# A 64-row seventh tile of pairs, a regrouped head, and the fans' last rows on ScalarE's queue

### Which function is being tuned?

```python
e = stack([tbl_f[ids[:, f]] for f in range(39)], axis=1)          # 512 x 39 x 16
h1 = einsum('bfd,bqd,hfq->bhd', e, e,  W0)                        # W0: 128 x 39 x 39
h2 = einsum('bfd,bqd,hfq->bhd', e, h1, W1)                        # W1: 128 x 39 x 128
z  = sum(concatenate([h1, h2], axis=1), axis=2)                   # 512 x 256
h  = relu(concatenate([z, dense_ctx], axis=1) @ W_top1 + b_top1)  # 272 -> 512
h  = relu(h @ W_top2 + b_top2)                                    # 512 -> 256
y  = h @ W_top3                                                   # 256 -> 1
```

### What does the change do?

The seventh tile of pairs has 64 rows instead of 78. To make that possible, each fan gets its own list of rotations and the first and sixth tiles grow to 128 and 120 rows, with 11 and 3 last rows of the fans. The seventh tile's products are formed by two VectorE instructions, the columns of one group of a couple on partitions 0 to 63 and those of the other on 64 to 127, and TensorE multiplies the two halves into two different banks. ScalarE copies out layer 1 by couples of banks. In the head, VectorE marks the rows of both batch tiles before it selects; small constants move from VectorE to ScalarE; five lookups of the second batch tile, not three, come before the turning; the sum of the layer-1 weights comes later; the layer-2 weights are loaded in two parts; and the warming instructions are matmuls, 14 and 4, instead of transposes, 12 and 8. The fans' last rows are two more transfers per step, on SyncE's queue in steps 1 to 3 and on ScalarE's queue from step 4 (the fifth) on. The hunks that the text speaks of (ACT is ScalarE's queue, SP SyncE's):

```diff
-FANS = (9, 21)
-TILES = ((0, 0, 3), (0, 1, 3), (0, 2, 3), (0, 3, 3), (1, 3, 3), (1, 2, 3), (1, 1, 2))
+FANS = ((2, 18, 19, 28), (3, 14, 17, 11))
+MORE = (11, 3)
+HALF = P // 2
+TILES = ((0, 0, ROWS + MORE[0]), (0, 1, ROWS), (0, 2, ROWS), (0, 3, ROWS), (1, 3, ROWS), (1, 0, ROWS + MORE[1]), (1, 1, HALF))
 NT = len(TILES)
+NF = NT - 1
...
-TURNED = PLAIN[-1] + ROWS
+TURNED = P
...
-LOOK_EARLY = 3
-LOOK_MORE = (3, 4, 5)
-LOOK_LAST = (2, 2, 6)
-SELECT_LATE = {(1, 6): (3, 4), (2, 6): (5,), (3, 0): (6,)}
-WARM = (12, 8)
-PLAIN_ACT = {1: (3,), 2: (1, 2, 3), 3: (1, 2, 3)}
-def gram_at(s):
-    return 3 if s == 1 else 1
+LOOK_EARLY = 5
+LOOK_MORE = (5, 6)
+SELECT_LATE = {(1, NT - 1): LOOK_MORE}
+WARM = (14, 4)
+PLAIN_ACT = {2: (1, 2, 3), 3: (1, 2, 3)}
+MORE_ACT = 4
+W1_EARLY = 20
+def grams_at(s):
+    if s % CHUNKS == 0 or s == 1:
+        return {}
+    return {1: 0, 3: 1} if s == 2 else {1: s - 1}
...
-        ROUNDS = (T, L[0], Z, L[1])
+        ROUNDS = (L[0], L[1], T, Z)
...
+        def couple(s, p):
+            if p == 0:
+                return layer_banks
+            return tower_banks if s % CHUNKS else gram_banks
...
+        def half_pairs(s, h):
+            return pairs[h * HALF:(h + 1) * HALF, pair_slot(s, NF), 0:2 * P]
...
-            sp.dma_start(w1_t[:], w1).then_inc(w1_in, 16)
+            sp.dma_start(w1_t[:, 0:W1_EARLY, :], w1[:, 0:W1_EARLY, :]).then_inc(w1_in, 16)
+            sp.wait_ge(x_landed[0], 16 * LARGE)
+            sp.dma_start(w1_t[:, W1_EARLY:FIELDS, :], w1[:, W1_EARLY:FIELDS, :]).then_inc(w1_in, 16)
...
-                    for j in range(BLOCKS):
-                        first = FANS[fan] + j
-                        sp.dma_start(fan_stack(fan, s, slice(j * FIELDS, (j + 1) * FIELDS)),
-                                     turned_cols(t, c, slice(first, first + FIELDS))
+                    for j, first in enumerate(FANS[fan]):
+                        if j == BLOCKS and s >= MORE_ACT:
+                            continue
+                        n = FIELDS if j < BLOCKS else MORE[fan]
+                        sp.dma_start(fan_stack(fan, s, slice(j * FIELDS, j * FIELDS + n)),
+                                     turned_cols(t, c, slice(first, first + n))
...
+            def make_picks():
...
+            def make_ones():
...
+            def load_more(s):
+                t, c = divmod(s, CHUNKS)
+                act.wait_ge(x_kept, kept_act(t))
+                act.wait_ge(x_kept_dve, kept_dve(t))
+                act.wait_ge(pair_formed, NT * (s - 1))
+                for fan in range(len(FANS)):
+                    act.dma_start(fan_stack(fan, s, slice(ROWS, ROWS + MORE[fan])),
+                                  turned_cols(t, c, slice(FANS[fan][BLOCKS], FANS[fan][BLOCKS] + MORE[fan]))
+                                  ).then_inc(stack_in[s % 2][len(PLAIN) - 1 + fan], 16)
...
-            def keep_rows(s):
-                act.wait_ge(tile_used, NT * (s + 1))
-                if s == 0:
-                    for g in range(GROUPS):
-                        last = nc.scalar.activation(h1_rows[:, 0, g, :], SIDE[g][:, 0:P], ACT.Copy)
-                    last.then_inc(rows_kept, 1)
+            def keep_rows(s, p):
+                act.wait_ge(rows_done, 2 * s + p + 1)
+                if s >= 2 and p == 0:
+                    act.wait_ge(gram_done, s - 1)
+                if s == 0 and p == 0:
+                    nc.scalar.activation(h1_rows[:, 0, 0, :], SIDE[0][:, 0:P], ACT.Copy)
+                    nc.scalar.activation(h1_rows[:, 0, 1, :], SIDE[1][:, 0:P], ACT.Copy).then_inc(rows_kept, 1)
                     return
-                if s >= 2:
-                    act.wait_ge(gram_done, s - 1)
-                nc.scalar.activation(h1_rows[:, s % 2, :, :], L[s % 2][:].rearrange("p (g q) -> p g q", q=HID),
-                                     ACT.Copy).then_inc(rows_kept, 1)
+                nc.scalar.activation(h1_rows[:, s % 2, 2 * p:2 * p + 2, :], couple(s, p)[:, 0:2, 0:P], ACT.Copy
+                                     ).then_inc(rows_kept, 1)
...
+            make_picks()
+            make_ones()
...
-                        keep_rows(s - 1)
+                        if s == 1:
+                            keep_rows(0, 0)
+                        keep_rows(s - 1, 1)
                     if s == 1 and g in COLS0_AT:
                         keep_xdiag(0, COLS0_AT.index(g))
-                    if c and g == gram_at(s):
-                        keep_gram(s - 1)
+                    if g in grams_at(s):
+                        keep_gram(grams_at(s)[g])
...
+                    if s and g == 2:
+                        keep_rows(s, 0)
+                        if c < 2 and s + 2 >= MORE_ACT:
+                            load_more(s + 2)
...
-                    keep_rows(s)
+                    keep_rows(s, 1)
                     if t + 1 < BTILES:
                         for r in ROUNDS_ACT:
                             keep_turned(t + 1, r)
+                        load_more(s + 1)
...
+                        load_more(s + 2)
...
-                at = pair_at(s, n)
-                if at >= PAIR_RING:
-                    dve.wait_ge(tile_used, at - PAIR_RING + 1)
-                nc.vector.tensor_tensor(pairs[0:rows, pair_slot(s, n), :], plain_stack(plain, s, slice(0, rows)),
-                                        other, ALU.mult).then_inc(pair_formed, 1)
+                if s >= 2 and n < NF:
+                    dve.wait_ge(tile_used, NF * (s - 2) + n + 1)
+                elif s >= 2:
+                    dve.wait_ge(rows_done, 2 * (s - 1))
+                one = plain_stack(plain, s, slice(0, rows))
+                if n < NF:
+                    nc.vector.tensor_tensor(pairs[0:rows, pair_slot(s, n), :], one, other, ALU.mult
+                                            ).then_inc(pair_formed, 1)
+                    return
+                for h in range(2):
+                    last = nc.vector.tensor_tensor(half_pairs(s, h).rearrange("r (p q) -> r p q", q=P),
+                                                   one.rearrange("r (p h q) -> r p h q", h=2, q=P)[:, :, h, :],
+                                                   other.rearrange("r (p h q) -> r p h q", h=2, q=P)[:, :, h, :], ALU.mult)
+                last.then_inc(pair_formed, 1)
...
-            for i in range(NS):
-                mark_rows(0, i)
-            dve.wait_ge(own_done, 1)
-            for slot in range(2):
-                for b in range(SHARE):
-                    nc.vector.tensor_copy(x_diag[:, slot, :, FIELDS, b],
-                                          own[:, b:b + 1].to_broadcast([P, CHUNKS * GROUPS])).then_inc(ones_done, 1)
-            for i in range(2):
-                nc.vector.tensor_copy(ident_twice[:, i * FIELDS:(i + 1) * FIELDS], ident[0:FIELDS, 0:FIELDS]
-                                      ).then_inc(ident_doubled, 1)
-            dve.wait_ge(ident_doubled, 2)
-            for fan in range(len(FANS)):
-                first = ident_twice[:, FANS[fan]:FANS[fan] + 1]
-                window = bass.AP(tensor=first.tensor, offset=first.offset,
-                                 ap=[list(first.ap[0]), [1, BLOCKS], [1, FIELDS]])
-                nc.vector.tensor_copy(fan_pick[:, fan, :].rearrange("p (j f) -> p j f", f=FIELDS), window
-                                      ).then_inc(fan_picked, 1)
-            for plain in range(1, len(PLAIN)):
-                first = ident_twice[:, PLAIN[plain]:PLAIN[plain] + 1]
-                window = bass.AP(tensor=first.tensor, offset=first.offset,
-                                 ap=[list(first.ap[0]), [0, BLOCKS], [1, FIELDS]])
-                nc.vector.tensor_copy(plain_pick[:, plain - 1, :].rearrange("p (j f) -> p j f", f=FIELDS), window
-                                      ).then_inc(fan_picked, 1)
+            for t in range(LOOK_TILES):
+                for i in range(NS):
+                    mark_rows(t, i)
             for l in range(NL):
                 select(0, l)
-            for i in range(NS):
-                mark_rows(1, i)
-            dve.wait_ge(w0_in, 32)
-            nc.vector.tensor_tensor(w0_t[0:ROWS, :, :], w0_a, w0_b, ALU.add).then_inc(w0_kept, 1)
             for l in range(LOOK_EARLY):
                 select(1, l)
             repeat_fields(0)
+            dve.wait_ge(w0_in, 32)
+            nc.vector.tensor_tensor(w0_t[:], w0_a, w0_b, ALU.add).then_inc(w0_kept, 1)
...
+            def last_tile(s, p, out):
+                for h in range(2):
+                    rows = slice(h * HALF, (h + 1) * HALF)
+                    last = nc.tensor.matmul(out[h], half_pairs(s, h)[:, p * P:(p + 1) * P], w0_t[rows, NF, :],
+                                            start=False, stop=True)
+                last.then_inc(rows_done, 1)
...
+                for n in range(NF):
+                    rows = TILES[n][2]
                     pe.wait_ge(pair_formed, n + 1)
                     for g in range(GROUPS):
```

(146 more changed lines are left out.)

54 lines of the change are left out of this document (27 added, 27 removed).

### Where does the old version spend its time?

The page is one execution under the profiler, slowest core; times in us unless marked ns, Lnnn a source line. Parts: engine busy times, 40 slices in busy tenths (PEclk is TensorE's granted clock), DMA queues, the critical chain, the costliest instruction groups (busy, mean ns, idle before and its releaser), DMA issues.

```text
span 230.3 us, 5249 instructions
## 1 busy us (share of the span) xinstructions
PE 216.4 (94%) x2164; PEld 202.9 (88%) x2164; DVE 124.4 (54%) x231; ACT 49.2 (21%) x112; POOL 115.0 (50%) x122
## 2 busy tenths in 40 slices
PE   3495989999999999999999999999999999999996
PEld 2393966999989999999999999999999999999895
DVE  6689857787172346676323567663235668630001
ACT  0007123023213601212136012121360112122002
POOL 5777777777777777777777777720000000000000
PEclk9997697999999999999999999999999999999999
DMA  6599105745001265455012655540015554300000
GB/s 186 151 310 434 40 6 161 211 134 150 7 6 11 49 187 183 128 157 177 6 10 49 188 180 164 161 133 0 3 49 179 185 156 154 119 3 0 0 3 0
DMA packets 16555, 25.52 MB, mean 111 GB/s; under 512 B 4269, under 2 KB 6818, under 8 KB 16404
## 3 DMA queue, kind: packets, MB, share of 16 engines
q1 hardware_dynamic: 11658, 20.99, 28.1%
q0 software_dynamic: 3648, 0.94, 4.5%
q10 hardware_dynamic: 1226, 3.26, 4.4%
HBM read 7.20 MB, written 0.00 MB: 31 GB/s over the span
## 4 chain that ended last, share of the span: by engine, by line
PE 87%; DVE 5%; DMA 4%; issue 2%; ACT 1%; ACTq 0%; DVEq 0%
PE layer_bank L990 40%; PE tower_bank L1055 16%; PE gram_bank L1034 7%; PE gram_bank L900 4%; DMA image_sb<-image 4%; PE gram_bank L973 2%; PE tower_bank L1121 2%; PE layer_bank L931 2%; DVE chosen L691 1%; DVE pairs L735 1%; PE turn_bank L1012 1%; PE tower_bank L1068 1%; PE tower_bank L1067 1%; PE gram_bank L951 1%; PE layer_bank L973 1%
## 5 line engine op out<-in xcount | busy, mean ns | idle before, releaser
L432 POOL DMA_INDIRECT x<-tbl,idx x114 | 114.1, 1001 | 35.9 <-issue 34.4
L990 PE MATMUL layer_bank<-w_t,pairs 117*128 117x128 f32 x840 | 100.7, 278 | 0.3
L990 PEld LDWEIGHTS layer_bank<-w_t,pairs 117*128 117x128 f32 x840 | 96.2, 192 | 2.5 <-DVE pairs L735 0.9
L735 DVE TENSOR_TENSOR pairs<-stacks 117x512 f32<-117x512 f32 x90 | 58.0, 688 | 13.8 <-DMA stacks<-x_turned 11.9
L1055 PE MATMUL tower_bank<-lookup_space,w_t 128*128 128x128 f32 x312 | 35.8, 274 | 0.0
L1055 PEld LDWEIGHTS tower_bank<-lookup_space,w_t 128*128 128x128 f32 x312 | 35.1, 189 | 0.3
L746 DVE COPY lookup_space<-gram_bank 128x320 f32<-128x320 f32 x32 | 14.2, 486 | 24.5 <-PE gram_bank L1034 23.1
L735 DVE TENSOR_TENSOR pairs<-x_turned,stacks 117x512 f32<-117x512 f32 x15 | 10.4, 693 | 17.5 <-DMA stacks<-x_turned 16.6
L526 ACT ACTIVATE h_rows<-layer_bank 128x512 f32<-128x512 f32 x15 | 9.0, 597 | 49.9 <-PE layer_bank L990 49.9
L537 ACT ACTIVATE lookup_space<-gram_bank 128x320 f32<-128x320 f32 x32 | 12.2, 435 | 30.0 <-PE gram_bank L1034 27.4
L1034 PE MATMUL gram_bank<-x_diag,h_rows 32*128 32x80 f32 x512 | 18.1, 278 | 0.0
(11 more groups left out here) (112 smaller groups left out, 156.7 us busy)
## 6 DMA issues: line engine op xcount, KB each, us to landing
stacks<-x_turned SPq DMA_DIRECT2D x38, 234.0 KB
stacks<-x_turned SPq DMA_DIRECT2D x90, 78.0 KB
w_t<-w SPq DMA_DIRECT2D x1, 2496.0 KB, 12.6
x<-tbl,idx POOLq DMA_INDIRECT x114
stacks<-x_turned ACTq DMA_DIRECT2D x7, 234.0 KB
image_sb<-image ACTq DMA_DIRECT2D x1, 880.0 KB, 8.2
image_sb<-image ACTq DMA_DIRECT2D x1, 640.0 KB, 5.0
wt_sb<-wt SPq DMA_DIRECT2D x1, 512.0 KB, 5.6
```

The costliest lines, as they stand in the source:

```text
L432: nc.gpsimd.indirect_dma_start(out=x2[:, t % 2, f * DIM:(f + 1) * DIM], out_offset=None, in_=tables[f], in_offset=bass.IndirectOffsetOnAxi ...
L735: nc.vector.tensor_tensor(pairs[0:rows, pair_slot(s, n), :], plain_stack(plain, s, slice(0, rows)), other, ALU.mult).then_inc(pair_formed, 1)
L990: last = nc.tensor.matmul(L[s % 2][:, g * P:(g + 1) * P], pairs[0:rows, pair_slot(s, n), g * P:(g + 1) * P], w0_t[0:rows, n, :], start=(n ...
```

### What were the times without the change?

| | before |
|---|---|
| time, median of 3 runs (lowest to highest) | 231.07 us (230.28 to 232.27) |
| the profiled execution's own time | 232.16 us |
| span of the profile | 230.3 us |
| busy: TensorE matmul / weight load | 216.4 us (94%) / 202.9 us (88%) |
| busy: VectorE / GpSimd / ScalarE | 124.4 us (54%) / 115.0 us (50%) / 49.2 us (21%) |
| layer-1 matmuls of steps 1 to 15, busy | 100.7 us in 840 records |
| transfers | 25.52 MB, mean 111 GB/s |
| chain that ended last | TensorE 87%, VectorE 5%, transfers 4% |
| mean granted TensorE clock, share of full speed | 0.978 |

### What happened to the run time?

Change in run time: +3.4%.

The changed kernel takes 239.13 us (median of 4 runs, 238.66 to 240.87), beside 231.67 us for the kernel before in the same sessions: a ratio of 1.034, 95% interval 1.025 to 1.042. It is slower.

What follows compares the result with a forecast made beforehand. TensorE was taken to bound the kernel from about 46 us on, VectorE the head. Gains of 7.4, 1.63 and 2.0 us, 11.0 us off 231.07, gave 220.1, stated as 220.5 us with a little VectorE loss; range 216 to 226 us.

Steps and rivals of the forecast that it cites:

- The two small loads per step are few bytes and should not delay the others.: Two small fan loads per step on ScalarE's queue: few bytes, expected not to delay the other transfers; no time charged.
- A pair of halves costs what one matmul did, so that a step pays for 26 matmuls instead of 28, 7.4 us in all.: Layer-1 steps on TensorE: two 64-row matmuls run side by side, 0.46 us less per step, 7.4 us over 16 steps.
- Six lookup matmuls leave the time behind the first step, 1.63 us.: Behind the first step: six lookup matmuls (12 records, 1.63 us) move ahead into time when TensorE waits for VectorE.
- VectorE's head ends 2.0 us earlier.: Head on VectorE: second marking and weights' sum move, two selects come in, 0.5 us off for a later lookup: 2.0 us.
- The slower way, 241 us: the halves do not overlap and the stacks come too late.: Three later batch tiles: one 4.5 us stack wait each reaches TensorE, 13.5 us less the head's 3.6; slower's chance 0.03.

### Why was the prediction wrong?

The forecast was 220.5 us, 11 us faster. The kernel took 239.13 us, 7.5 us slower. The main cause is at the end of each batch tile: ScalarE issues two small loads, 0.8 us each, ahead of the copy of the gram blocks for which layer 2 waits. TensorE stands idle for 1.3 us there, and at two of three boundaries its granted clock falls to 1.2 GHz for a while behind this, so that layer 2 takes 10.58 us instead of 8.94. The three boundaries cost 8.0 us more than before, 0.7 us of it in the matmuls that turn the next embeddings, which now follow half-height ones; with the two loads moved behind the copy, 7.3 us of it came back. The second cause is that TensorE pays for every change between full-height and half-height matmuls, which makes a step 0.34 us slower instead of 0.46 us faster. With the loads moved alone the kernel took 234.42 us, with the seventh tile in 78 rows alone 234.48 us, with both 229.59 us beside 233.19 us for the kernel before. In the traces the loads' place cost 7.3 us and the halves 4.5 us of span (237.3 against 232.8 us with the tile in 78 rows), while the stretch up to the end of step 3 was 4.2 us shorter than before. Measured against the forecast the halves are the larger miss, 7.4 us forecast as gained and 4.5 us lost; the loads had been put at nothing.

Point by point:

- *The two small loads per step are few bytes and should not delay the others.* This step failed. They were judged by their bytes (22 and 6 KB) and by the transfers they might delay; what they cost is the time in which ScalarE issues them, 0.73 to 0.84 us each for 22 and 6 KB alike, and ScalarE's copy of the gram blocks stands behind it: at the first boundary the blocks were formed at 73.15 us, and the copy started at 74.58 us. With two loads of these sizes added to the kernel before, into a buffer nobody reads, it took 236.74 us, 5.2 us more. The Trainium skill, "DMA: Bandwidth & Descriptors", section "Issuing engines are not separate DMA queues", says that issuing from several engines only saves the sequencer's time to start a transfer, "which is usually small relative to the DMA itself". Here the copy waited for 1.6 us of issuing and not for the transfers, so that the issuing alone was the cost.
- *A pair of halves costs what one matmul did, so that a step pays for 26 matmuls instead of 28, 7.4 us in all.* The overlap is right: issued twice, the second pair took 0.23 us. What failed is the step from there to the sum. Going over to half height takes 0.2 us (0.42 us for the first pair instead of 0.22) and coming back 0.19 us (1.53 instead of 1.34 us for the next 12 records), and the new step does it twice. Per step, two matmuls' time saved, 0.45 us, stands against 2 x 0.39 = 0.78 us, 0.33 us lost; 0.34 us were measured (7.85 against 7.51 us). With four matmuls of 78 rows instead of the halves a step takes 7.51 us again. The Trainium skill, "TensorEngine Tiling (Array Packing)", section "Key Properties", states that changing the tiling mode drains TensorE; these 0.2 us each way agree with it.
- The price stood in the trace before the change. The same 14 records took 1.76 us behind matmuls of 39 rows, 32 rows or, as here, a single column, and 1.56 us elsewhere, and the step of 6.45 us taken for 28 x 0.23 us was 28 x 0.223 us and one such return of 0.2 us: the same 56 records took 6.25 us in a place where no such neighbour stood before them. The 0.43 us of four 16-row matmuls, from which the overlap was read, is likewise 0.2 us more than one matmul's 0.22. These lines are from the chain of waits of the kernel before:

```profile
95.53 1.56 PE layer_bank L990 x14
97.09 0.53 PE tower_bank L1129 x4
97.62 1.76 PE layer_bank L990 x14
```

- *Six lookup matmuls leave the time behind the first step, 1.63 us.* Right in kind: the lookups there went from 2.44 to 1.55 us, 0.89 us, and the stretch up to the end of step 3, where two later lookups had stood, is 1.4 us shorter.
- *VectorE's head ends 2.0 us earlier.* It ended 0.16 us earlier. With both batch tiles' rows to spread first, TensorE starts the lookups at 11.57 instead of 10.13 us, so VectorE's selects start 1.47 us later, not 0.5; and behind the dense matmuls TensorE waited 1.49 us for ScalarE, which held VectorE up by 1.19 us more.
- The start was 2.84 us shorter all the same, 1.78 us of it because the first step went in 6.20 instead of 7.98 us: the granted clock from 36 to 40 us was 1.00 there and 0.70 in the profile before. With the loads moved behind the copy, the same start had a stretch at 0.57 and took 3.4 us longer. In the six profiled executions with this start the granted clock from 36 to 44 us was 1.00 in four and 0.57 in two; in the two with the start before it was 0.79. How much of the gain is lasting was not tried by itself.
- *The slower way, 241 us: the halves do not overlap and the stacks come too late.* The time was near, the mechanism another. VectorE's wait for stacks hardly rose (30.8 against 28.5 us), and the halves overlap. With both causes taken out, and the steps faster, that wait was 40.6 us and cost about 1.1 us at one boundary. Late stacks did become the limit when SyncE's queue carried the fans' last rows: 11 issues take 8.9 us, a step 7.85 us, and the kernel took 239.88 us.

### What carries over to other kernels?

Price a transfer on the engine that issues it, by the issue's own duration and by what stands behind it in that engine's order: a load of a few KB belongs behind the copy on which TensorE waits. Count the changes in a loop between matmuls of 78 to 128 rows, which followed one another here without a price, and those of 64 or fewer rows, not only the overlapped matmuls: two overlapped halves save one matmul's 0.22 us and each excursion costs 0.39 us, so one pair at a time is a loss. (By these numbers two pairs in a row would gain a little; this is an estimate, not tried.) And read the same group of records behind different neighbours in the trace, since a mean over a step hides what the neighbours cost.

### What was not expected of the hardware?

- Behind the same idle time TensorE's granted clock now fell to 1.2 GHz, now stayed at 2.4 GHz: in the changed kernel layer 2 took 10.58 us at the first and third boundary, behind 1.34 and 1.30 us without a matmul, and 8.95 us at the second, behind 1.31 us. With the seventh tile in 78 rows it took 10.58 and 10.41 us at the first and second and 8.95 us at the third.
- An issue of a transfer on SyncE's or ScalarE's queue took about 0.75 to 0.8 us for 234 KB, 78 KB, 22 KB and 6 KB alike (medians of 0.77 us for SyncE's 234 KB, 0.75 us for its smaller ones and 0.81 us for ScalarE's in the changed kernel; single ones on SyncE's queue up to 1.9 us), so that the number of issues, not the bytes, set the pace of SyncE's queue.
